# Two gather stages of a graph network kernel: one-hots made per slot in the first, sums by identity matmuls with a ring of ten in the second

**Trace summary.** One profiled execution on the slowest core, in us unless ns is written; L12 is line 12 of the kernel. 1 busy time (PEld: TensorE's weight loads), 2 busy tenths in 40 slices (PEclk: granted clock), 3 DMA queues, 4 the chain that ended last, 5 costly groups with the idle time before them and its releaser, 6 DMA issues. The chain is left out here.

```text
span 10399.5 us, 87710 instructions
## 1 busy us (share of the span) xinstructions
PE 3460.5 (33%) x23278; PEld 2355.6 (23%) x23278; DVE 2151.5 (21%) x5807; ACT 1277.4 (12%) x2056; POOL 5995.9 (58%) x6272
## 2 busy tenths in 40 slices
PE   3344444333443334349961111111111111111113
PEld 1222222222222222238841111111111111111111
DVE  2111111111111111137751111111111111111112
ACT  0000000000000000016660000000000000000001
POOL 6666666666666666640006666666666666666663
PEclk7666666666666666669975555555555555555555
DMA  3222222222222222225522111111111111111111
GB/s 79 67 67 70 66 68 68 67 68 67 67 68 67 66 67 69 67 77 164 165 78 56 43 43 42 42 43 43 42 43 43 43 42 43 43 43 42 43 43 32
DMA packets 800180, 638.14 MB, mean 61 GB/s; under 512 B 532451, under 2 KB 618703, under 8 KB 799368
## 3 DMA queue, kind: packets, MB, share of 16 engines
q1 hardware_dynamic: 553308, 326.50, 11.7%
q0 software_dynamic: 200416, 208.55, 11.1%
q10 hardware_dynamic: 46400, 102.52, 3.0%
HBM read 528.15 MB, written 108.90 MB: 61 GB/s over the span
## 5 line engine op out<-in xcount | busy, mean ns | idle before, releaser
L1193 POOL DMA_INDIRECT X<-x_scratch,idx_ring x3125 | 2987.2, 956 | 1889.0 <-DVE idx_ring L1248 923.4
L371 POOL DMA_INDIRECT Z<-in_x_dram,src_idx x3125 | 2978.5, 953 | 1602.1 <-issue 890.7
L1222 PE MATMUL PS<-hot_c,msg_c 128*64 128x48 f32 x6250 | 811.5, 310 | 4022.3 <-ACT msg_c L1208 2662.1
L416 PE MATMUL PS<-ZT,W_sb 128*64 128x320 f32 x2500 | 1193.1, 618 | 2726.2 <-ACT ZT L457 2339.7
L1222 PEld LDWEIGHTS PS<-hot_c,msg_c 128*64 128x64 f32 x6250 | 713.5, 223 | 4120.5 <-issue 3963.8
L416 PEld LDWEIGHTS PS<-ZT,W_sb 128*64 128x64 f32 x2500 | 395.1, 184 | 3165.6 <-ACT ZT L457 2290.0
L524 DVE BATCH_NORM_STATS2 stats<-PS 128x320 f32 (+1 forms) x624 | 279.5, 489 | 3681.4 <-remote 3344.4
L1253 DVE TENSOR_TENSOR table<-table,PS 64x48 f32 x625 | 130.1, 208 | 3954.9 <-DMA Z<-in_edge_attr_dram 2997.4
L457 ACT ACTIVATE ZT<-PS 128x640 f32<-128x640 f32 x625 | 430.5, 703 | 4150.9 <-remote 3485.4
L1208 ACT ACTIVATE msg_c<-E 128x320 f32<-128x320 f32 x625 | 293.2, 469 | 4537.3 <-DVE E L1245 2516.3
L405 PE MATMUL PS<-ident,Z 128*128 128x128 f32 x3125 | 635.9, 350 | 7.1 <-issue 7.1
(11 more groups left out here) (134 smaller groups left out, 1853.8 us busy)
## 6 DMA issues: line engine op xcount, KB each, us to landing
Z<-in_edge_attr_dram SPq DMA_DIRECT2D x625, 160.0 KB
E<-in_edge_attr_dram SPq DMA_DIRECT2D x625, 160.0 KB
h_scratch<-h_ring ACTq DMA_DIRECT2D x312, 320.0 KB
hT<-h_scratch SPq DMA_DIRECT2D x312, 320.0 KB
Z<-in_x_dram,src_idx POOLq DMA_INDIRECT x3125
X<-x_scratch,idx_ring POOLq DMA_INDIRECT x3125
x_nodes<-in_x_dram SPq DMA_DIRECT2D x1, 3125.0 KB
x_ring<-in_x_dram SPq DMA_DIRECT2D x25, 125.0 KB
```

What stands on the lines that cost most here:

```text
L371: nc.gpsimd.indirect_dma_start(out=Z[:, r, j, 0:D], out_offset=None, in_=x, in_offset=bass.IndirectOffsetOnAxis(ap=src_idx[:, n:n + 1], ax ...
L416: nc.tensor.matmul(PS[ab * D:(ab + 1) * D, bank + c, 0:HC], W1_sb[:, :], ZT[:, s % 2, c * HC:(c + 1) * HC], start=True, stop=True)
L1193: nc.gpsimd.indirect_dma_start(out=X[:, s, j, :], out_offset=None, in_=x1_dram, in_offset=bass.IndirectOffsetOnAxis(ap=idx_ring[:, s, j:j ...
L1222: last = nc.tensor.matmul(PS[D:P, s % 2, 0:WIN], msg[:, s, j, :], hot[:, s, j, :], start=(j == 0), stop=(j == TG - 1))
```

**Starting point.**

| what | value |
|---|---|
| time, median of 3 runs (lowest to highest) | 10382.51 us (10381.84 to 10382.99) |
| the profiled execution's own time | 10402.31 us |
| its span in the trace | 10399.5 us |
| busy: GpSimd (POOL) | 5995.9 us, 58% |
| busy: TensorE (PE) | 3460.5 us, 33% |
| busy: VectorE (DVE) | 2151.5 us, 21% |
| busy: ScalarE (ACT) | 1277.4 us, 12% |
| DMA, mean over the span | 61 GB/s |

**Computes.**

```python
def _L0_gnn_ref(x, edge_attr, ...):
    row, col = (edge_index[0], edge_index[1])
    msg = _mlp(jnp.concatenate([x[row], edge_attr], axis=1), W1, b1, g1, be1)
    sums = jax.ops.segment_sum(msg, col, num_segments=N)
    cnt = jax.ops.segment_sum(jnp.ones((msg.shape[0],), msg.dtype), col, num_segments=N)
    agg = sums / jnp.maximum(cnt, 1.0)[:, None]
    return _mlp(jnp.concatenate([x, agg], axis=1), W2, b2, g2, be2)

def _L1_gnn_ref(x, edge_index, edge_attr, W, b, eps):
    msg = jax.nn.relu(x[src] + edge_attr)
    agg = jax.ops.segment_sum(msg, dst, num_segments=x.shape[0])
    h = (1.0 + eps) * x + agg
    return jax.nn.relu(h @ W.T + b)

x = _layernorm(x + _L0_gnn_ref(x, edge_attr_64, ...), axis=-1)
x = _layernorm(x + _L1_gnn_ref(x, edge_index, edge_attr_64, ...), axis=-1)
```

**Patch.** In the first gather stage the one-hot is made for one slot at a time, the second of a pair after the work on the pair before, and TensorE waits for the one-hot of each slot. In the second gather stage X and E have ten slots; TensorE adds E and X into PSUM by two matmuls with the identity, and ScalarE reads the ReLU's input from there; the gathers are unrolled and read their indices straight from `src_idx`; the buffer of a slot is free for the next gather when the second identity matmul has ended (`sum_put`). The segment sums go to five banks of PSUM in turn instead of two.

```diff
@@ first gather stage
-                        if ab == 0:
-                            pe.wait_ge(hot_ready, at(k, 10, q + 1))
+                        pe.wait_ge(hot_ready, at(k, BODY, s + 1))
...
-                            one_hot(k, q + 1, 1 if slots < BODY and q + 1 == slots // 2 else 2)
+                            one_hot(k, 2 * q + 2)
                             pair(k, q, firsts)
+                            if 2 * q + 3 < slots or slots == BODY:
+                                one_hot(k, 2 * q + 3)
@@ second gather stage
-            E = sb(here, "E", [P, S, TG, D])
-            X = sb(here, "X", [P, S, TG, D])
+            RING = 2 * S
+            E = sb(here, "E", [P, RING, TG, D])
+            X = sb(here, "X", [P, RING, TG, D])
...
                 def _(pool):
-                    pool.wait_ge(idx_first, 1)
-                    def turn(i):
-                        for s in range(S):
-                            reuse(pool, idx_ready[s], i)
-                            reuse(pool, sum_ready[s], i)
+                    for g in range(G):
+                        r = g % RING
+                        if g >= RING:
+                            pool.wait_ge(sum_put, g + 1 - RING)
                             carry_wait(pool)
-                            for j in range(TG):
...
+                        for j in range(TG):
+                            n = g * TG + j
+                            nc.gpsimd.indirect_dma_start(
+                                out=X[:, r, j, :], out_offset=None, in_=x1_dram,
+                                in_offset=bass.IndirectOffsetOnAxis(ap=src_idx[:, n:n + 1], axis=0)
+                            ).then_inc(gathered[r], 16)
...
+                    def edge_sum(k, s):
+                        r = s % RING
+                        wait_at(pe, msg_ready, k, BODY, s - 1)
+                        pe.wait_ge(e_loaded[r], at(k, 32, 16 * (s // RING) + 16))
+                        nc.tensor.matmul(PS[:, s % 2, 0:HC], ident[:, :], E[:, r, :, :].rearrange("p t c -> p (t c)"),
+                                         start=True, stop=False)
+                        pe.wait_ge(gathered[r], at(k, 32 * TG, 16 * TG * (s // RING) + 16 * TG))
+                        nc.tensor.matmul(PS[:, s % 2, 0:HC], ident[:, :], X[:, r, :, :].rearrange("p t c -> p (t c)"),
+                                         start=False, stop=True).then_inc(sum_put, 1)
+
+                    def segment_sum(k, s):
+                        pe.wait_ge(hot_ready, at(k, BODY, s + 1))
+                        pe.wait_ge(msg_ready, at(k, BODY, s + 1))
+                        wait_at(pe, added, k, BODY, s + 1 - S)
+                        for j in range(TG):
+                            last = nc.tensor.matmul(PS[D:P, 2 + s % S, 0:WIN], msg[:, s % S, j, :], hot[:, s % S, j, :],
+                                                    start=(j == 0), stop=(j == TG - 1))
+                        last.then_inc(summed, 1)
+
+                    def body(k, slots):
+                        for s in range(slots):
+                            if not (slots < BODY and s == slots - 1):
+                                edge_sum(k, s + 1)
+                            segment_sum(k, s)
...
-                            act.activation(msg[:, s, :, :], E[:, s, :, :], ACT.Relu).then_inc(msg_ready[s], 1)
+                            act.activation(msg[:, s % S, :, :].rearrange("p t c -> p (t c)"), PS[:, s % 2, 0:HC],
+                                           ACT.Relu).then_inc(msg_ready, 1)
...
-                            nc.vector.tensor_tensor(E[:, s, :, :], X[:, s, :, :], E[:, s, :, :],
-                                                    ALU.add).then_inc(sum_ready[s], 1)
-
-                            nc.vector.tensor_copy(idx_ring[:, s, :],
-                                                  src_idx[:, ds(i * (S * TG) + (S + s) * TG, TG)]
-                                                  ).then_inc(idx_ready[s], 1)
```

More of the change, by code:

```diff
@@ L134, in gnn_kernel @@
         gathered_x = [ctx.enter_context(nc.semaphore(f"gathered_x{s}")) for s in range(2 * S)]
-        gathered_x1 = [ctx.enter_context(nc.semaphore(f"gathered_x1{s}")) for s in range(S)]
+        gathered_x1 = [ctx.enter_context(nc.semaphore(f"gathered_x1{s}")) for s in range(2 * S)]
         gathered_general = ctx.enter_context(nc.semaphore("gathered_general"))
@@ L505, in _, with one_hot @@
                     dve.wait_ge(s_w, 16 * WEIGHTS)
-                    def one_hot(k, q, slots):
-                        wait_at(dve, dense_done, k, BODY, 2 * q + 2 - 10)
+                    def one_hot(k, s):
+                        wait_at(dve, dense_done, k, BODY, s + 1 - 10)
                         nc.vector.tensor_tensor(
[L510 to L513, removed]
+                            hot[:, s // 2 % 5, s % 2, :, :], window[:, :].unsqueeze(1).to_broadcast([P, TG, WIN]),
+                            rel5[:, ds(at(k, BODY, s), 1), :].rearrange("p g t -> p (g t)").unsqueeze(2)
+                            .to_broadcast([P, TG, WIN]), ALU.is_equal).then_inc(hot_ready, 1)
                     def count(k, s, firsts):
@@ L549, in body @@
                                                     ALU.add).then_inc(h_ready, 1)
-                    one_hot(0, 0, 2)
+                    one_hot(0, 0)
+                    one_hot(0, 1)
                     all_bodies(dve, body)
@@ L1153, in gnn_kernel @@
         with ExitStack() as here:
-            E = sb(here, "E", [P, S, TG, D])
-            X = sb(here, "X", [P, S, TG, D])
+            RING = 2 * S
+            E = sb(here, "E", [P, RING, TG, D])
+            X = sb(here, "X", [P, RING, TG, D])
             msg = sb(here, "msg_c", [P, S, TG, D])
             hot = sb(here, "hot_c", [P, S, TG, WIN])
-            e_loaded = sems("c_e_loaded")
+            e_loaded = [sem(f"c_e_loaded{r}") for r in range(RING)]
             gathered = gathered_x1
[L1160 to L1164, removed]
+            sum_put = sem("sum_put")
+            hot_ready = sem("c_hot_ready")
+            msg_ready = sem("c_msg_ready")
+            summed = sem("c_summed")
             added = sem("c_added")
-            idx_first = sem("idx_first")
             x1_kept = sem("x1_kept")
@@ L1171, in _, with load @@
                 def _(sp):
-                    def turn(i):
-                        for s in range(S):
[L1174 to L1181, removed]
+                    def load(k, s):
+                        wait_at(sp, sum_put, k, BODY, s + 1 - RING)
+                        sp.dma_start(E[:, s % RING, :, :], edge_v[at(k, BODY, s)]).then_inc(e_loaded[s % RING], 16)
+                    def body(k, slots):
+                        for s in range(slots):
+                            load(k, s)
+                            if isinstance(k, int) and k == 0 and s == RING - 1:
+                                sp.dma_start(x_nodes[:, :], x1_v).then_inc(x1_kept, 16)
+                    all_bodies(sp, body)
                     sp.wait_ge(x1_kept, 16)
@@ L1185, in _ @@
                 def _(pool):
-                    pool.wait_ge(idx_first, 1)
-                    def turn(i):
-                        for s in range(S):
-                            reuse(pool, idx_ready[s], i)
-                            reuse(pool, sum_ready[s], i)
-                            carry_wait(pool)
-                            for j in range(TG):
[L1193 to L1196, removed]
@@ L1198, in _ @@
-                    turn(0)
-                    with pool.Fori(1, SB) as i:
-                        turn(i)
+                    for g in range(G):
+                        r = g % RING
+                        if g >= RING:
+                            pool.wait_ge(sum_put, g + 1 - RING)
+                            carry_wait(pool)
+                        for j in range(TG):
[4 more added lines that the diff above has]
+                            ).then_inc(gathered[r], 16)
@@ new lines, in _, with body @@
+                @block.tensor
+                def _(pe):
+                    def edge_sum(k, s):
[15 more added lines that the diff above has]
+                        last.then_inc(summed, 1)
+                    def body(k, slots):
+                        for s in range(slots):
+                            if not (slots < BODY and s == slots - 1):
+                                edge_sum(k, s + 1)
+                            segment_sum(k, s)
+                    edge_sum(0, 0)
+                    all_bodies(pe, body)
@@ L1202, in _ @@
                 @block.scalar
                 def _(act):
[L1204 to L1207, removed]
-                            act.activation(msg[:, s, :, :], E[:, s, :, :], ACT.Relu).then_inc(msg_ready[s], 1)
[L1210 to L1228, removed]
+                    def body(k, slots):
+                        for s in range(slots):
+                            act.wait_ge(sum_put, at(k, BODY, s + 1))
```

(33 more changed lines are left out.)

**Forecast.** GpSimd's 3125 indirect gathers were taken as the bound. At the first stage's 7.33 us a slot the second stage takes about 4,570 us, some 240 less, leaned to 260 for lighter DMA traffic: 10,120 us, range 9,900 to 10,250.

**After the run.** The edit saved 2.6% of the run time.

The kernel after takes 10110.13 us (median of 8 runs, 10103.75 to 10118.97) against 10382.17 us beside it: a ratio of 0.974, 95% interval 0.9729 to 0.975, or 272 us less. The profiled execution's span is 10107.1 us.

The account below looks back on a forecast made before the run.

Parts of the forecast that it names:

- GpSimd's gathers set the pace: Both gather stages: they go at the pace of GpSimd's 3125 indirect gathers, the other engines idling for most of that time.
- their waits are what can be won: Second gather stage: about 4,800 us against about 3,900 back to back; the surplus is GpSimd's 923 us of waits.
- the first stage's 7.33 us a slot shows what the second will do: Second gather stage: at the first stage's pace it takes about 4,570 us, some 240 us less than now.
- the forecast of 260 us less: Whole gain, in the second gather stage: some 240 us from the first stage's pace, leaned slightly further to 260.
- VectorE's copy sits behind gathers that have not landed: Second gather stage: GpSimd waits 923 us for VectorE's copy of indices, itself held up by gathers still to land.
- they land late even ten slots on: First gather stage, ring of ten: it still stalls, 610 us in 4,000 us, 176 times, so gathers land late.
- a deeper ring buys part of it: Second gather stage: doubling the ring removes only part of the stalls.
- the identity matmuls stay off the path: Second gather stage: two cost about 2.5 us a slot beside 1.3 for the segment sum, under 4 of 7 us.
- the smaller one-hots of the first stage do nothing: First gather stage: they move VectorE work that has idle time around it, so no gain.
- lighter DMA traffic might give a little more: Second gather stage: its DMA traffic is lighter than the first stage's, so the gain leans from 240 us to 260.
- The way to slower: TensorE's in-order chain delays release; deeper gather queue served at 7.9 us a slot, giving 10,500 us; chance of slower 0.10.

**Why the time came out as predicted, and the reason did not.**

**The cause.** A stop is a gap of over 0.5 us between two of GpSimd's gathers; TensorE tells the others that a matmul has ended by incrementing a semaphore, and in the gather stages these increments come late. All 124 stops in the second stage of the kernel before, and 119 of the 168 after, have two parts: a wait until TensorE's held increment comes (4.3 us in the median, before and after), and the way from there to the next gather. In the kernel before, VectorE stood at its table addition for that increment and then had a register load, one-hot, sum and copy to do, 3.05 us; in the kernel after GpSimd waits for TensorE itself, 0.72 us. Summed over the stops, this second part fell from 375 us to 92 us, 283 us less. The waits came out 23 us longer in sum, as there are more stops, and the gathers' own time 17 us shorter: 277 us together, which is what the stage lost from its first gather to its last (4801.6 to 4524.5 us), of 272 us in the whole time.

**That GpSimd's gathers set the pace, and that their waits are what can be won: right.** The gathers' busy time moved by 17 us (2987.2 to 2970.2), the gap between two without a wait stayed at 0.30 us, and the waits fell from 923 to 648 us.

**That the first stage's 7.33 us a slot shows what the second will do: right in size.** The second stage came to 7.24 us a slot. But the ring of ten was not why the two are alike. In the first stage, too, GpSimd waits directly for a TensorE increment (of the transposes) and meets held increments: around one stop of the kernel before TensorE's last transposes had ended at 2492.30 us, and ScalarE, which reads them, and GpSimd went on at 2504.65 and 2505.42. Its waits between 500 and 4500 us were 610 us before and 615.6 after. (The forecast's own sums are a little off: 7.33 us a slot makes 4,581 us, not 4,570, and some 220 us less, not 240; 7.9 us a slot makes about 10,520 us, not 10,500.)

That the time came so near to the forecast of 260 us less is in part luck. Which slot a stop settles at decides whether VectorE's register load lies behind the late increment: in later runs, with the kernel before at 10194.28 us, the same change gained 135 us.

**That VectorE's copy sits behind gathers that have not landed, that they land late even ten slots on, and that a deeper ring buys part of it: wrong.** This is the step that failed. The last gather packet ahead of a stop starts 2.1 us after the gather's issue; in a stop of the kernel after, at 7542.6 us, no DMA packet moved and no engine worked from 7543.95 to 7546.80, and the increment recorded at 7546.90 was of a matmul that had ended 24.6 us before. By the Trainium skill (DMA: Bandwidth & Descriptors, "Anatomy of one DMA — SWDGE (gpsimd) path") a DMA issued from GpSimd takes about 2.0 us plus its bytes / 436e3 us. An estimate from that page for one gather of 32 KB is 2.1 us. The trace agrees: the last landing recorded ahead of a stop of the kernel after came 2.2 us (median) after the issue. With five slots instead of ten the kernel kept its gain (10049.25 us where before took 10199.24 and the kernel after 10059.41), and twenty gave nothing (10076.49). With ten slots and unrolled gathers, but the sum on VectorE, it took 10175.42 us, so that the gain was nearly gone. And the kernel before with nothing but its table addition moved four slots later took 10066.97 us, with five slots and its sum on VectorE. The error was to take a wait that ends late for data that comes late, with no row that showed a landing.

**That the identity matmuls stay off the path: right.** TensorE's matmuls take (692.2 + 586.9 + 661.9) / 625 = 3.1 us a slot, of 7.24; the estimate was under 4.

**That the smaller one-hots of the first stage do nothing: as far as the trace shows, right.** Its gathers took 4580.6 us before and 4581.1 us after. It was not run by itself.

**That lighter DMA traffic might give a little more: not shown.** With five, ten and twenty slots the stage's gathers take 4496 to 4498 us, first to last, in the later runs; the stops grow with the number of gathers ahead of them, and no run changed the traffic.

**The way to slower, a deeper queue that is served more slowly: did not come.** With twenty slots the stage's gathers take 4496.1 us, with five 4498.1.

**What to carry to other kernels.**

Read a stop in order of time before you name its cause, and count which slot's result the waiting engine needs: if that result is long made and the DMA engines stand still while the consumer waits, the data is there, and the semaphore is what is late. Where an increment comes late in bunches, count what the waiting engine still has to do behind it before others are let go, and let the late increment release the pacing engine directly, or do the work that needs it some slots later. A deeper buffer does not help where the stop grows with the work done ahead of it.

**What was not expected of the hardware.**

TensorE's semaphore increments are held while GpSimd issues indirect gathers back to back. In the kernel before, from the end of a slot's segment sum to VectorE's table addition, which waits for nothing else, it takes 4.50 us in the mean and up to 16.71 us; in the kernel after, from the sum of X and E to ScalarE's ReLU, 9.9 us in the mean and up to 52 us. In the middle stage, where there are no gathers, all 625 increments of the segment sum are recorded 0.01 us after the matmul's modelled end. VectorE's increments are not held: in the second stage of the kernel before ScalarE starts at most 0.04 us after VectorE's sum has ended.

With work queued up, TensorE's own instructions come late as well. In the kernel before with its table addition moved four slots later, the ten matmuls of a segment sum, which start within 1.0 us in the kernel before, need more than 2 us in 242 of 625 slots, up to 25.2 us; around one stop they come 2.8 us apart, until 3.3 us after the last gather's end, and then faster. This may be the same thing, TensorE's completions passing slowly, but no run shows that.

The hold grows by 0.16 to 0.20 us a gather and is worked off when GpSimd stops: 5 us behind 25 gathers, 11.62 behind 70, 20.18 behind 130. So a gather in the second stage costs its 0.95 us, 0.30 us of issue and this debt, and where the way from a held increment to the next gather is kept short the 3125 gathers take 4496 to 4525 us, whether the ring has five, ten or twenty slots. Whether the issuing by GpSimd, the gathers' DMA traffic or the recording of the trace holds the increments, and where, is open: no run here separates them.
